# Attention contexts with the operands of the matrix product exchanged

## The edit

The values become the stationary operand and the turned probabilities the moving one, so that contexts come out turned (features x tokens). In the near parts each head pair's 32 (padded) columns go to one of four column groups of the output; the far parts and the third tile write all 128. The denominators are made by separate products with constant 0/1 matrices (`near1`, `far1`) in columns 128 to 255 of the same bank, in the same turned layout, each repeated over the 8 features of its head. VectorE takes the reciprocal of all of them and writes `cT` directly; `turn_ctx`, `ctxT_copy` and `cn` are gone, and the rows of the output weights are reordered on the host. In `ATTENTION` the projections move from slots 18, 21, 23 to 17, 20, 22 and context 6 from 20 to 19; one normalisation moves from unit 9 to 8.

```diff
-C2, C2_W = columns(cosk=..., sink=..., m16=H, m4=4, m8=H2, valid=1, cosq=NQ, sinq=NQ)
+C2, C2_W = columns(cosk=..., sink=..., m16=H, m4=4, near1=48, far1=144, valid=1, cosq=NQ, sinq=NQ)
-        vpair = sb("vpair", [P, NB, H2, 2, DH + 1])
+        vpair = sb("vpair", [P, NB, H2, 48])
-        vbd2 = sb("vbd2", [R2, NB, 2, H2, DH + 1])
+        vbd2 = sb("vbd2", [R2, NB, 2, 144])
-        rden = sb("rden", [P, 3, H])
-        cn = sb("cn", [P, 3, D])
+        rden = sb("rden", [P, 3, P])
...
# GpSimd, block_last_values: two operations become one
-                nc.gpsimd.tensor_copy(bd[:, :, :, DH], m8.to_broadcast([R2, 2 * NB, H2]))
-                nc.gpsimd.tensor_tensor(bd[:, :, :, 0:DH], v2[:]..., m8..., ALU.mult).then_inc(v2_ready, 1)
+                nc.gpsimd.tensor_tensor(vbd2[:]...[:, :, 16:144]...[:, :, :, 0:16], v2[:]...,
+                                        diagonal.to_broadcast([R2, 2 * NB, 4, 16]), ALU.mult).then_inc(v2_ready, 1)
...
# ScalarE
-            def ctxT_copy(t):
-                r = ATT_ROWS[t]
-                act.wait_ge(cT_ps, t + 1)
-                nc.scalar.copy(cT[:, t, 0:r], ctx_ps[t][:, TC:TC + r]).then_inc(cT_ready, 1)
...
# VectorE, ctx_norm
-                cv = ctx_ps[t][0:r, 0:H * (DH + 1)].rearrange("q (h d) -> q h d", h=H)
-                then(nc.vector.reciprocal(rden[0:r, t, :], cv[:, :, DH]))
-                nc.vector.tensor_tensor(cn[0:r, t, :]..., cv[:, :, 0:DH],
-                                        rden[0:r, t, :, None].to_broadcast([r, H, DH]), ALU.mult).then_inc(cn_ready, 1)
+                num, den = ctx_ps[t][:, 0:r], ctx_ps[t][:, DEN:DEN + r]
+                then(nc.vector.reciprocal(rden[:, t, 0:r], den))
+                nc.vector.tensor_tensor(cT[:, t, 0:r], num, rden[:, t, 0:r], ALU.mult).then_inc(cT_ready, 1)
...
# VectorE, at the start (before: vpair zeroed, then its columns of ones)
+            nc.vector.memset(vbd2[:], 0.0).then_inc(pair_blank, 1)
+            nc.vector.memset(vpair[:], 0.0).then_inc(pair_blank, 1)
...
-                if m == 9:
+                if m == 8:
                     normalise([7], 7)
...
# TensorE, context
                 if p == 6:
-                    pe.wait_ge(x1_ready, 1)
-                    for b, q0, q1_ in batches(t):
+                    for at, n, b, q0, q1_ in [(0, 0, b, q0, q1_) for b, q0, q1_ in batches(t)] + [(DEN, 1, 0, 0, 64)]:
                         for j in range(2):
-                            last = nc.tensor.matmul(ctx_ps[t][q0:q1_, j * w_:(j + 1) * w_],
+                            shift = slice(16 - 16 * j, 144 - 16 * j)
+                            last = nc.tensor.matmul(ctx_ps[t][:, at + q0:at + q1_], cc["far1"][0:R2, shift] if n else vbd2[:, b, j, shift],
                                                     probT[0:R2, 1, 2 * P + j * 64 + q0:2 * P + j * 64 + q1_],
-                                                    vbd2[:, b, j].rearrange("r h d -> r (h d)"), start=True, stop=True)
+                                                    start=(at + q0 + j == 0), stop=(j == 1), skip_group_check=True)
                 elif part < 2:
-                    for j in range(4):
-                        n = 4 * part + j
-                        last = nc.tensor.matmul(ctx_ps[t][:, 2 * n * (DH + 1):2 * (n + 1) * (DH + 1)],
-                                                probT[:, p % 2, j * P:(j + 1) * P], vpair[:, t, n].rearrange("r e d -> r (e d)"),
-                                                start=(n == 0), stop=False, skip_group_check=True)
+                    shift = slice(16 - 16 * part, 48 - 16 * part)
+                    for a, b in (num, den):
+                        for c in range(4):
+                            values_ = cc["near1"][:, shift] if a else vpair[:, t, 4 * part + c, shift]
+                            last = nc.tensor.matmul(ctx_ps[t][32 * c:32 * c + 32, a:b], values_, probT[:, p % 2, c * P:(c + 1) * P],
+                                                    start=(part == 0 and a == 0), stop=False, skip_group_check=True)
                 else:
-                    for j in range(2):
-                        last = nc.tensor.matmul(ctx_ps[t][:, j * w_:(j + 1) * w_], probT[0:R2, p % 2, j * P:(j + 1) * P],
-                                                vbd2[:, t, j].rearrange("r h d -> r (h d)"), start=False, stop=True, skip_group_check=True)
+                    for a, b in (num, den):
+                        for j in range(2):
+                            shift = slice(16 - 16 * j, 144 - 16 * j)
+                            last = nc.tensor.matmul(ctx_ps[t][:, a:b], cc["far1"][0:R2, shift] if a else vbd2[:, t, j, shift],
+                                                    probT[0:R2, p % 2, j * P:(j + 1) * P], start=False, stop=(j == 1), skip_group_check=True)
...
-            def turn_ctx(t):
-                r = ATT_ROWS[t]
-                pe.wait_ge(cn_ready, t + 1)
-                nc.tensor.transpose(ctx_ps[t][:, TC:TC + r], cn[0:r, t, :], ident[0:r, 0:r]).then_inc(cT_ps, 1)
...
 ATTENTION = {i: [("scores", j)] for j, i in enumerate(SCORES_AT)} | {
     15: [("turn_probs", 0), ("turn_probs", 1), ("down", EXP_UNIT - 4), ("context", 0), ("turn_probs", 2), ("context", 1)],
     16: [("turn_probs", 3), ("context", 2)],
-    17: [("turn_probs", 4), ("context", 3), ("turn_ctx", 0)],
-    18: [("turn_probs", 5), ("context", 4), ("project", 0)],
-    19: [("context", 5)],
-    20: [("context", 6), ("turn_ctx", 1)],
-    21: [("project", 1)],
-    22: [("turn_ctx", 2)],
-    23: [("project", 2)],
+    17: [("turn_probs", 4), ("context", 3), ("project", 0)],
+    18: [("turn_probs", 5), ("context", 4)],
+    19: [("context", 5), ("context", 6)],
+    20: [("project", 1)],
+    22: [("project", 2)],
 }
...
-        "ow": a["L0_xattn_o_w"].T,
+        "ow": a["L0_xattn_o_w"].T[order],
```

More of the change, by code:

```diff
@@ L96 @@
 C1, C1_W = columns(ident=P, half=8, eps=1, thr=E * E)
-C2, C2_W = columns(cosk=NB * S_CTX, sink=NB * S_CTX, m16=H, m4=4, m8=H2, valid=1, cosq=NQ, sinq=NQ)
+C2, C2_W = columns(cosk=NB * S_CTX, sink=NB * S_CTX, m16=H, m4=4, near1=48, far1=144, valid=1, cosq=NQ, sinq=NQ)
 AW, AW_W = columns(ctxT=NB * S_CTX, kw=D, kws=D, vw=D, ctx2T=NB * R2, ctx1T=NB * P, bias=5, gw=E, qw=D, qws=D, ow=D)
@@ L180, in build @@
         ctx_ps = [att[1], bank[4], att[1]]
-        TC, PC = 256, 384
+        DEN, PC = 128, 384
         ld_xf, ld_xa, ld_x7 = sem("ld_xf"), sem("ld_xa"), sem("ld_x7")
@@ L204, in build @@
         pT_done, pT_read, ctx_done = sem("pT_done"), sem("pT_read"), sem("ctx_done")
-        cn_ready, cT_ps, cT_ready = sem("cn_ready"), sem("cT_ps"), sem("cT_ready")
+        cT_ready = sem("cT_ready")
         o_ps, x1_ready = sem("o_ps"), sem("x1_ready")
@@ L339, in block_last_values @@
                 pool.wait_ge(v_ready, 1)
-                m8 = cc["m8"][0:R2, None, :]
-                bd = vbd2[:].rearrange("r b j h d -> r (b j) h d")
-                nc.gpsimd.tensor_copy(bd[:, :, :, DH], m8.to_broadcast([R2, 2 * NB, H2]))
-                nc.gpsimd.tensor_tensor(bd[:, :, :, 0:DH], v2[:].rearrange("r b (j h d) -> r (b j) h d", j=2, h=H2),
-                                        m8[:, :, :, None].to_broadcast([R2, 2 * NB, H2, DH]), ALU.mult).then_inc(v2_ready, 1)
+                pool.wait_ge(ld_c2, 16)
+                diagonal = cc["far1"][0:R2, 16:144].rearrange("r (c w) -> r c w", w=32)[:, None, :, 0:16]
+                nc.gpsimd.tensor_tensor(vbd2[:].rearrange("r b j w -> r (b j) w")[:, :, 16:144].rearrange("r n (c w) -> r n c w", w=32)[:, :, :, 0:16],
+                                        v2[:].rearrange("r b (j c w) -> r (b j) c w", j=2, w=16),
+                                        diagonal.to_broadcast([R2, 2 * NB, 4, 16]), ALU.mult).then_inc(v2_ready, 1)
             def scale_hidden(m):
@@ L451, in deviation @@
                 nc.scalar.activation(sd[:, a:b], mv[:, a:b, 1], ACT.Sqrt, bias=cc["eps"]).then_inc(sd_ready, 1)
-            act.wait_ge(pair_blank, 1)
-            nc.scalar.activation(sd[:, NT:NT + 1], vpair[:, 0, 0, 0, DH:DH + 1], ACT.Sqrt).then_inc(root_table, 1)
+            act.wait_ge(pair_blank, 2)
+            nc.scalar.activation(sd[:, NT:NT + 1], vpair[:, 0, 0, 0:1], ACT.Sqrt).then_inc(root_table, 1)
             act.wait_ge(root_table, 1)
@@ L474, in _ @@
                         attend_exp(range(3))
-                    for step, n in ATTENTION.get(i, []):
-                        if step == "turn_ctx":
-                            ctxT_copy(n)
                 if m == NCH - 1:
@@ L601, in values @@
                 dve.wait_ge(ld_vb, 16)
-                dve.wait_ge(pair_blank, 1)
+                dve.wait_ge(pair_blank, 2)
                 nc.vector.tensor_tensor(v2[:], value_ps[0:R2, NB * D:2 * NB * D].rearrange("k (b d) -> k b d", b=NB),
@@ L608, in values @@
                     last = nc.vector.tensor_tensor(
-                        vpair[rows_, :, :, e, 0:DH], both(value_ps[rows_, 0:NB * D])[:, :, :, e, :],
```

(25 more changed lines are left out.)

## What the kernel has to compute

```python
# cross attention, on layernorm(x); ctx_1024 gives keys and values
scores = einsum('bhqd,bhqwd->bhqw', rope(q) * d**-0.5, rope(k)_window)
scores = where(mask, -inf, scores)
e = exp(scores - max(scores))
probs = e / sum(e)
ctx = einsum('bhqw,bhqwd->bhqd', probs, v_window)
x = x + ctx.reshape(B, S, D) @ o_w.T + o_b
# mixture of experts, on layernorm(x)
combine = top2(softmax(h @ gate_w.T)) * 2.5 (normalised)
g = silu(h @ w_gate[e]) * (h @ w_up[e])
x = x + sum_e combine[:, e] * (g @ w_down[e]) + shared_mlp(h)
```

## The kernel as it stood

| | |
|---|---|
| time, median of 3 runs (lowest to highest) | 99.77 us (99.47 to 99.84) |
| the profiled execution's own time | 99.95 us |
| its span in the profile, instructions | 98.1 us, 1427 |
| PE busy | 83.3 us (85%) |
| DVE busy | 79.1 us (81%) |
| POOL busy | 58.1 us (59%) |
| ACT busy | 54.5 us (56%) |
| granted TensorE clock | full in all slices |

### One profiled run, no edit

How to read it: one execution, slowest core, us unless ns; L and a number is a source line. 1 busy time by engine, 2 the same in 40 slices (tenths; PEclk the granted TensorE clock), 3 DMA queues, 4 the chain that set the end, 5 groups by cost and what they waited for, 6 DMA issues and landing times.

```text
span 98.1 us, 1427 instructions
## 1 busy us (share of the span) xinstructions
PE 83.3 (85%) x421; PEld 63.2 (64%) x421; DVE 79.1 (81%) x174; ACT 54.5 (56%) x105; POOL 58.1 (59%) x55
## 2 busy tenths in 40 slices
PE   0001999998589999989999999999999999999970
PEld 0001787754355577968877688877878787787860
DVE  1077958998999999396799899997785889998980
ACT  0604479896406399944625448698524557546700
POOL 0030555887970949393999985700027999499500
PEclk9999999999999999999999999999999999999999
DMA  2699896105991000000000000000499700000003
GB/s 48 198 366 406 325 414 259 40 7 168 423 330 51 0 0 3 0 0 0 0 7 0 0 3 0 0 0 7 66 362 374 251 25 0 0 0 0 0 0 107
DMA packets 4199, 10.40 MB, mean 106 GB/s; under 512 B 592, under 2 KB 2128, under 8 KB 3936
## 3 DMA queue, kind: packets, MB, share of 16 engines
q1 hardware_dynamic: 3328, 9.21, 26.6%
q10 hardware_dynamic: 864, 1.11, 3.3%
HBM read 9.76 MB, written 0.56 MB: 105 GB/s over the span
## 4 chain that ended last, share of the span: by engine, by line
PE 64%; ACT 14%; DVE 7%; DMA 6%; issue 4%; ACTq 1%; DVEq 0%
PE bank L852 12%; PE bank L813 11%; PE bank L814 10%; PE bank L815 10%; DMA xr<-x_tiles 6%; PE bank L859 6%; ACT L435 3%; ACT sg L435 2%; PE bank L957 2%; ACT near L426 2%; ACT w_hi L402 2%; PE bank L788 2%; ACT hid_hi L442 2%; DVE hid_lo L674 2%; PE bank L910 1%
## 5 line engine op out<-in xcount | busy, mean ns | idle before, releaser
L355 POOL TENSOR_TENSOR hid<-raw,spread 128x512 f32<-128x512 f32 x22 | 34.4, 1579 | 16.9 <-DMA spread<-comb_rows 10.0
L435 ACT ACTIVATE sg<-bank 128x512 f32<-128x512 f32 (+1 forms) x28 | 16.7, 598 | 24.3 <-PE bank L815 24.1
L674 DVE TENSOR_TENSOR hid_lo<-hid,hid_hi 128x512 fp32r<-128x512 f32 (+1 forms) x27 | 24.7, 919 | 1.7 <-ACT hid_hi L442 1.7
L813 PE MATMUL bank<-xT_hi,w_hi 128*128 128x512 f32 (+1 forms) x55 | 22.9, 416 | 0.6 <-DVE hid L667 0.4
L814 PE MATMUL bank<-xT_lo,w_hi 128*128 128x512 f32 (+1 forms) x55 | 21.8, 396 | 0.0
L815 PE MATMUL bank<-xT_hi,w_lo 128*128 128x512 f32 (+1 forms) x55 | 21.7, 395 | 0.0
L323 POOL TENSOR_TENSOR w_lo<-w,w_hi 128x384 fp32r<-128x384 f32 x13 | 14.2, 1101 | 7.0 <-ACT w_hi L402 7.0
L667 DVE TENSOR_TENSOR raw<-sg,bank 128x512 f32<-128x512 f32 x22 | 15.0, 681 | 4.1 <-ACT sg L435 2.6
L442 ACT CAST hid_hi<-hid 128x512 fp32r<-128x512 f32 (+1 forms) x27 | 16.5, 616 | 0.5 <-DVE hid L667 0.5
L813 PEld LDWEIGHTS bank<-xT_hi,w_hi 128*128 128x128 f32 (+1 forms) x55 | 10.3, 187 | 4.4 <-issue 1.5
L815 PEld LDWEIGHTS bank<-xT_hi,w_lo 128*128 128x128 f32 (+1 forms) x55 | 10.2, 186 | 2.6
(11 more groups left out here) (137 smaller groups left out, 124.1 us busy)
## 6 DMA issues: line engine op xcount, KB each, us to landing
spread<-comb_rows SPq DMA_DIRECT2D x2, 1024.0 KB, 8.7
w<-wall SPq DMA_DIRECT2D x2, 768.0 KB, 11.6
spread<-comb_rows SPq DMA_DIRECT2D x2, 768.0 KB, 5.2
spread<-comb_rows SPq DMA_DIRECT2D x4, 256.0 KB, 3.7
w<-wall SPq DMA_DIRECT2D x1, 576.0 KB, 10.3
c_sb<-c SPq DMA_DIRECT2D x1, 488.5 KB, 7.4
w<-wall SPq DMA_DIRECT2D x1, 384.0 KB, 8.5
outT<-xrT SPq DMA_DIRECT2D x3, 128.0 KB, 6.3
```

The lines of the kernel that those rows point to most:

```text
L355: nc.gpsimd.tensor_tensor(hid[:, m % 4, :], raw[:, m % RAW, :], spread[:, min(c - NSH, E), :], ALU.mult).then_inc(scaled, 1)
L435: nc.scalar.activation(sg[0:wc, m % 3, :], gate_bank(m)[0:wc, :], ACT.Silu).then_inc(silu_done, 1)
L674: nc.vector.tensor_tensor(hid_lo[0:wc, m % 4, :], hid[0:wc, m % 4, :], hid_hi[0:wc, m % 4, :].bitcast(F32), ALU.subtract).then_inc(lo_done, 1)
L813: nc.tensor.matmul(dst, wh, xT_hi[:, g, :], start=True, stop=False)
```

## Forecast, written ahead of the run

From about 44 us on, TensorE alone was taken to bound the kernel. Waits of 2.2 us, about 0.8 us less TensorE work and some 0.1 us of constant load were summed to +1.4 us: 101.1 us, range 99.0 to 102.8.

## On the chip

The edit cost 2.6% of the run time.

The changed kernel takes 102.38 us (median of 4 runs, 101.50 to 102.49) where the kernel before takes 99.63 us beside it: the ratio is 1.0255, with a 95% interval of 1.0194 to 1.0316. It is slower by 2.7 us; the interval leaves open whether that is more than 2%.

What follows compares the result with a forecast made beforehand.

Steps and rivals of the forecast that it cites:

- TensorE has hardly a gap from 44 us on: From about 44 us the chain of waits lies on TensorE alone, so its work and any new wait elsewhere both count.
- TensorE's work was said to end about 0.8 us lower: TensorE over the tail: between 0.8 us less and 0.5 us more work; the sum used about 0.8 us less.
- the three turns that are gone: On TensorE, three turns drop out, taking off about 0.6 us.
- The far part, estimated at 0.9: On TensorE, a far part of a context was put at 0.9 us instead of 0.40.
- The third tile, estimated at 1.0: On TensorE, the third tile's context was put at 1.0 us instead of 0.38.
- The reciprocals: On VectorE, 1.0 to 1.1 us for 128 elements; 2 us more in all, delaying the first projection about 0.9 us.
- The residual add waiting for the bias add until nearly 47 us: VectorE's first residual add, ahead of chunk 8's product, needs GpSimd's bias add, so VectorE stands until nearly 47 us.
- The last copy of turned probabilities: On VectorE, this copy was said to come some 2 us later than before.
- The 1.3 us wait of the last far context: On TensorE, the last far context waits about 1.3 us because the last copy of turned probabilities comes late.
- The 0.1 us for the larger constant load: A longer load of the constants adds some 0.1 us.
- The case for the other side, 98.9 us: Column groups fully side by side, freed ScalarE pulling GpSimd forward: no waits, 0.8 us saved; faster overall had 0.23.
- 2.2 us of waits: Waits: about 0.9 us for the first output projection in slot 17, about 1.3 us for the last far context.

## Review

### Why the kernel got slower, and where the forecast was right and wrong

The main cause is the order of the steps, not the exchange of the operands. With the exchanged operands and the slots of before, the kernel took 99.70 us, a ratio of 1.0009 (0.9969 to 1.0049) to the kernel before; with the new slots it took 102.38 us, 1.0255 (1.0194 to 1.0316). The new slots put attention steps ahead of work that the feed-forward chain waits for, on engines that work strictly in order, and TensorE, which had no slack there, stood. The chain of waits, which lay on TensorE alone in this stretch before, now runs over GpSimd and VectorE from 44 to 63.7 us, with 1.2 us of TensorE in it.

The loss has two parts, measured in the stretch of TensorE from context 3 to the second group's first gate product (17.98 us before, 20.25 after, 18.04 with all slots back).

- The first projection in slot 17. TensorE waits 0.55 us there for the context that VectorE is still dividing. VectorE then waits 0.78 us for GpSimd's bias add before it does the first residual add, and everything behind that add comes later, up to the copy of the last turned probabilities, for which TensorE waits again. With only the later steps put back this half was left (with the one normalisation that moved beside it), and cost 1.42 us; the kernel took 101.22 us (ratio 1.0160). With the bias add alone done earlier, the stretch became 0.55 us shorter.
- Context 6, the third tile's, in slot 19, with the two later projections a slot earlier. Two reciprocals (0.96 and 0.56 us) stand ahead of chunk 9's product, GpSimd idles 2.67 us for that product (1.63 with all slots back), then works on without a break, and the normalisation of the third tile comes late, so that TensorE waits while it turns the second group's tokens and before its router products. With only the first projection and that normalisation put back this half was left, and cost 1.04 us; the kernel took 101.59 us (ratio 1.0170). Context 6 was not put back without the projections, so its own share is read from the trace and not shown by a run.

Point by point:

- The forecast was 101.1 us with a range of 99.0 to 102.8, slower with a chance of 0.62. The direction and the range held; the likeliest time was 1.3 us too low, a loss of 1.4 us where 2.7 was measured.
- That TensorE has hardly a gap from 44 us on, so that its work and every new wait count alike, held for the waits: 2.27 of the 2.6 us of lost span arose in the stretch named above. But once the chain has left TensorE, less work on it need not shorten the kernel by as much, and adding work and waits up is only a rough sum.
- TensorE's work was said to end about 0.8 us lower. This is a mis-sized term: with the old slots it was even (18.04 us against 17.98). The two near parts in the stretch took 0.57 us each instead of 0.91 (start to start, 47.05 to 47.96 before), and the three turns that are gone gave some 0.6 us (by starts, with the products beside them), as estimated. The far part, estimated at 0.9, took 0.81 us undisturbed and 0.99 after a wait, instead of 0.36. The third tile, estimated at 1.0, took 1.26 us instead of 0.38, and that ate the gain. The 0.8 us was also the favourable end of a range (0.8 us less to 0.5 us more), taken without a reason; the sizes named for the pieces give 0.62 us less to 0.38 us more behind 44 us, and even these start from 1.07 us for a near part before, a modelled length where starts give 0.91.
- The reciprocals came out near the size said, 0.94 to 0.96 us for 128 columns where 1.0 to 1.1 was said, 1.7 us more in all (2.46 against 0.74) where 2 was said. That is in part luck: the two rows used, 146 ns for 4 columns and 249 ns for 16, give 8.6 ns a column and not some 7, and with it 1.2 us. In the new order their length matters little by itself: with a plain copy of 0.28 us in their place, the division left out, the kernel took 102.02 us, within the interval of the changed kernel. VectorE then waited 1.46 instead of 0.78 us for the bias add, and TensorE 0.93 instead of 0.30 us at the last far context.
- The residual add waiting for the bias add until nearly 47 us was foreseen, and it ran at 46.96. The wait was the one foreseen; the very time is luck, as GpSimd ended its scaling at 44.9 instead of 44.5 us and the bias add took 1.01 instead of 1.45 us. The last copy of turned probabilities, said to come 2 us later, came 1.2 us later within the stretch. The 1.3 us wait of the last far context did not come: TensorE, itself held up before, waited 0.30 us by the profile. By starts, the first half cost 0.62 us at the projection, 0.46 at the far context and 0.18 in a slower far part, 1.26 in all, not the 2.2 that was said.
- What was put at nothing is the second block: that context 6 beside context 5 puts two reciprocals in front of a product, and that this comes back some 8 us later as a wait for the second group's tokens. Turning them took 0.91 us from start to start instead of 0.36, and the router's first product came 0.83 us after the turn before it instead of 0.35, 1.03 us in all.
- The 0.1 us for the larger constant load can't be shown. In the profiled run the load of the attention tiles took 6.96 us instead of 6.17, but with the same constants and the old slots it took 6.22. With the new constants loaded last the kernel took 102.11 us, no clear difference.
- The case for the other side, 98.9 us, had the column groups side by side and GpSimd pulled forward by a ScalarE freed of three copies. Both came: the near parts ran in 0.57 us, and GpSimd, which before had waited 1.55 us for ScalarE ahead of a low half, began that one at 44.89 us without a wait, though no run shows that the missing copies were the reason. In the new slots TensorE's waits were there all the same; in the old slots none of the new ones was, and the kernel was still only even, as TensorE's work in the stretch had not become less.

The forecast's terms, 2.2 us of waits less 0.8 us and 0.1 us for the load, add up to 1.5 and not the 1.4 us stated. It took 0.9 us too much for the first block, nothing for the second (1.03 us), and gave TensorE a gain of 0.8 us that it didn't have. These errors cancel only in part: the direction was right for a cause that the runs show, but the loss was put at half its size. The exact share of each half in the whole time stays uncertain: either half put back alone won 0.9% of the time, with intervals of up to 0.8% to either side; the stretch of one profile each gives the sharper numbers.

### What to carry to other kernels

When a step is made shorter, don't move its followers forward at once: on engines that work in a fixed order, an earlier slot for a step whose inputs aren't there yet holds up everything behind it. Here that cost 2.7 us, where the same operations in the old slots cost nothing. Change the operation first with the old slots, then move one step at a time, and follow a delay on an unsaturated engine until it reaches the saturated one, which can be many microseconds later. Exchanging the operands paid here where the narrow side fits column groups (near parts, 0.91 to 0.57 us, with twice the records). It lost where the products stayed at full width and the denominators, which need products of their own, doubled their number (far part, 4 records to 8, 0.36 to 0.81 us), and where it gave up two column groups for the full width (third tile, 8 records to 12, 0.38 to 1.26 us).

### What the runs showed of the hardware

Products in four column groups run beside each other. A near part after the change is 16 records of 128 columns in 0.57 us, 36 ns each, while a far part of the full width is 8 records of the same 128 columns in 0.81 us, 101 ns each. Even at the rate of the full-width products of 512 columns, which follow each other by 0.23 us, 128 columns would take 58 ns one after another (an estimate from these rows), so 36 ns means overlap. At full width the number of columns hardly matters for these small fp32 products: the near part before took 114 ns a record for 18 columns, the far part before 90 ns for 72, the far part after 101 ns for 128. The Trainium skill, page "TensorEngine Tiling (Array Packing)", section "Key Properties", says that tiles of the array are independent and can load weights and multiply in parallel; the 36 ns of this trace agree.

VectorE's reciprocal costs far more for each column than a copy: 0.56 us for 64 columns and 0.94 to 0.96 for 128 are some 6 ns for each further column, a copy of the same shapes (0.225 us for 64, 0.275 to 0.291 for 128) some 1 ns. The Trainium skill, page "VectorE: DVE Perf Modes", section "First, the fixed hardware budget", says that reciprocal runs as an iterative division with a repeat count of 8. Eight times the copy's 0.9 ns would be 7.2 ns, an estimate that rests on that page; the 6 ns measured here are a little less, and they decide.
